# Expert matrices split by VectorE and transposed by DMA inside the attention loop

## What was changed

1. At the end of items 40 to 59 of the loop VectorE splits one 128x512 matrix into float16 high and low parts, a cast and a subtraction in SBUF: eight `w_out`, eight `w_in`, then `w1` and `w2` of layer 1's experts 0 and 1. DMA transposes the parts of `w_out`, `w1` and `w2` in the loop. The first six `w_in` parts lie in the space that `xn` and others use later, so VectorE's normalising waits for two products.
2. After the loop TensorE has no `w_out` transposes; each expert's product is twelve float16 matmuls in place of four float32 ones, and ScalarE has no copies of them.
3. GpSimd no longer makes low parts of experts 0 and 1 during layer 1's attention, and adds the output bias to `x` (`xb`) after expert 4's low parts, not ahead of the expert loop.
4. ScalarE casts the next expert's matrices after the second half of the GELUs. VectorE splits the first pair of hidden tiles ahead of the second normalising, and `keep_clock(18, 4)` becomes 8 transposes on either side of `norm_T`.

```diff
@@ -19,6 +19,9 @@
 ITEMS = HEADS * B
 PAIR_ITEMS = 2 * B
 E, FF = 8, 512
+W_OUT_ITEM = 40
+W_IN_ITEM = W_OUT_ITEM + 8
+W1_ITEM = W_IN_ITEM + 8
...
-        woT = sb("woT", [P, 2, FT, D])
+        w_outT = mid[:, :, :].rearrange("p e f -> p (e f)").bitcast(F16).rearrange("p (e i f n) -> p e i f n", e=E, i=2, f=FT)
+        w_in_last = sb("w_in_last", [P, 2, 2, FF], F16)
+        early16 = early[:, :].bitcast(F16).rearrange("p (e i n) -> p e i n", e=E - 2, i=2)
...
-        wparts = phl[:, :, :, :].rearrange("p a j n -> p (a j n)")[:, 0:2 * 4 * FF].rearrange("p (s w n) -> p s w n", s=2, w=4)
+        wparts = sb("wparts", [P, 2, 4, FF], F16)
...
+
+        def w_in_part(e, i):
+
+            return early16[:, e, i, :] if e < E - 2 else w_in_last[:, e - E + 2, i, :]
+
+        def w_out_part(e, i):
+
+            return wparts[:, e // 2 % 2, 2 * (e % 2) + i, :]
...
+
+            def w_out_T(e):
+
+                sp.wait_ge(w_out_parts_ready, e + 1)
+                src = wparts[:, e // 2 % 2, 2 * (e % 2):2 * (e % 2) + 2, :].rearrange("p i n -> p (i n)")
+                sp.dma_start_transpose(w_outT[:, e, :, :, :].rearrange("p i f n -> p (i f) n"), src).then_inc(w_outT_landed[e % 4], 16)
+
+            def expert_T(e, w):
+
+                if e < 2:
+                    sp.wait_ge(first_w_parts_ready, 2 * e + w + 1)
+                else:
+                    sp.wait_ge(expert_w_low_ready, 2 * e + w - 3)
+                    sp.wait_ge((up_made, down_made)[w], ((e - 1) * 2 * FT, (e - 1) * 4)[w])
+                v = slice(2 * w, 2 * w + 2)
+                sp.dma_start_transpose(wT[:, e % 2, v, :].rearrange("p w (i d) -> p (w i) d", d=D),
+                                       wparts[:, e % 2, v, :].rearrange("p w n -> p (w n)")
+                                       ).then_inc((expert_w1T_landed, expert_w2T_landed)[w][e % 2], 16)
@@ -324,28 +357,23 @@
                     half_in((n - B - 1) // 2, (n - B - 1) % 2)
                 if B + 2 * E < n <= B + 4 * E:
                     half_out((n - B - 2 * E - 1) // 2, (n - B - 2 * E - 1) % 2)
-                e = n - (ITEMS - 8)
+                e = n - W_IN_ITEM
                 if e in (0, 1):
                     load(sp, w1n[:, e, :, :], w1_v[:, e, :, :], w1_loaded[e])
                     load(sp, w2n[:, e, :], w2_v[:, e, :], w2_loaded[e])
+                if W_OUT_ITEM < n <= W_OUT_ITEM + E:
+                    w_out_T(n - W_OUT_ITEM - 1)
+                if W1_ITEM < n <= W1_ITEM + 4:
+                    expert_T(*divmod(n - W1_ITEM - 1, 2))
...
+            for e in range(E):
                 if e >= 2:
-                    sp.wait_ge((up_made, down_made)[w], ((e - 1) * 2 * FT, (e - 1) * 4)[w])
-                v = slice(2 * w, 2 * w + 2)
-                sp.dma_start_transpose(wT[:, e % 2, v, :].rearrange("p w (i d) -> p (w i) d", d=D),
-                                       wparts[:, e % 2, v, :].rearrange("p w n -> p (w n)")
-                                       ).then_inc((expert_w1T_landed, expert_w2T_landed)[w][e % 2], 16)
-
-            for e in range(E):
-                expert_T(e, 0)
-                expert_T(e, 1)
+                    expert_T(e, 0)
+                    expert_T(e, 1)
...
+                    pool.wait_ge(expert_w_high_ready, 2 * e + w - 3)
                     pool.tensor_tensor(wparts[:, e % 2, 2 * w + 1, :], src, wparts[:, e % 2, 2 * w, :],
                                        ALU.subtract).then_inc(expert_w_low_ready, 1)
 
-            low_weights(0)
-            low_weights(1)
             for c in range(2):
                 rsqrt_half(c, norm_var_ready, 3 + c, norm_rstd_ready)
-            pool.wait_ge(x1_ready, NT)
-            pool.tensor_tensor(xb[:, :, :], x_cur[:, :, :], rows1[:, 3, :].unsqueeze(1).broadcast_to([P, NT, D]),
-                               ALU.add).then_inc(xb_ready, 1)
             for e in range(2, E):
                 low_weights(e)
+                if e == 4:
+                    pool.wait_ge(x1_ready, NT)
+                    pool.tensor_tensor(xb[:, :, :], x_cur[:, :, :], rows1[:, 3, :].unsqueeze(1).broadcast_to([P, NT, D]),
...
-                    if e < 2:
-                        for j in range(QT):
-                            for i in range(2):
-                                act.wait_ge(probsT_landed[j][i], 16 * (ITEMS // 2))
-                    else:
-                        act.wait_ge((expert_w1T_landed, expert_w2T_landed)[w][e % 2], 16 * (e // 2))
+                    act.wait_ge((expert_w1T_landed, expert_w2T_landed)[w][e % 2], 16 * (e // 2))
                     nc.scalar.copy(wparts[:, e % 2, 2 * w, :], src).then_inc(expert_w_high_ready, 1)
-            def w_out_T(e):
-                act.wait_ge(w_outT_made, e + 1)
-                if e >= 2:
-                    act.wait_ge(moe0_made, e - 1)
-                nc.scalar.copy(woT[:, e % 2, :, :], bank(e % 2).rearrange("p (t n) -> p t n", t=FT)).then_inc(w_outT_copied, 1)
-
-            attended_high(ITEMS - 3)
-            w_out_T(0)
-            w_out_T(1)
-            attended_high(ITEMS - 2)
-            w_out_T(2)
-            w_out_T(3)
-            attended_high(ITEMS - 1)
-            for e in range(4, E):
-                w_out_T(e)
-                if e in (4, 6):
-                    high_weights(e // 2 - 2)
+            for n in range(ITEMS - 3, ITEMS):
+                attended_high(n)
...
+                hidden(e, s, 1)
                 if e + 2 < E:
                     high_weights(e + 2)
-                hidden(e, s, 1)
             for e in range(E):
                 expert(e, e % 2)
...
+
+            def parts(src, high, low, s):
+
+                link(nc.vector.tensor_copy(high, src))
+                nc.vector.tensor_tensor(low, src, high, ALU.subtract).then_inc(s, 1)
...
@@ -870,6 +882,23 @@
                     attended_low(n - LAG)
                 if n > LAG:
                     accumulate(n - LAG - 1)
+                if W_OUT_ITEM <= n < W_IN_ITEM:
+                    e = n - W_OUT_ITEM
+                    dve.wait_ge(w_out_loaded, 32 * E)
+                    if e >= 4:
+                        dve.wait_ge(w_outT_landed[e % 4], 16)
+                    parts(w_out_sb[:, e, :], w_out_part(e, 0), w_out_part(e, 1), w_out_parts_ready)
+                if W_IN_ITEM <= n < W1_ITEM:
+                    e = n - W_IN_ITEM
+                    dve.wait_ge(w_in_loaded, 32 * E)
+                    parts(w_in_sb[:, e, :, :].rearrange("p t d -> p (t d)"), w_in_part(e, 0), w_in_part(e, 1), w_in_parts_ready)
+                if W1_ITEM <= n < W1_ITEM + 4:
+                    e, w = divmod(n - W1_ITEM, 2)
+                    dve.wait_ge((w1_loaded, w2_loaded)[w][e], 16)
+                    for i in (0, 1) if e == 0 else (2, 3):
+                        dve.wait_ge(w_outT_landed[i], 32)
+                    src = (w1n[:, e, :, :].rearrange("p t d -> p (t d)"), w2n[:, e, :])[w]
+                    parts(src, wparts[:, e, 2 * w, :], wparts[:, e, 2 * w + 1, :], first_w_parts_ready)
 
             def half_variances(c, eps, s):
                 variances(4 * c, 4 * c + 4, eps, s)
@@ -896,6 +925,7 @@
                                             ALU.subtract, ALU.mult).then_inc(s, 1)
 
 
+            dve.wait_ge(moe0_made, 2)
             for c in range(2):
                 dve.wait_ge(norm_rstd_ready, c + 1)
                 normalise(c, x_cur, norm_ready)
@@ -1063,10 +1093,10 @@
                     normalise(0, x_cur, norm_ready)
 
 
-            def low_hidden(e, c, static):
+            def low_hidden(e, c, static, pairs=range(0, FT, 2)):
                 if not (static and e == 0):
                     dve.wait_ge(down_made, e * 4 + (2 * c - 2))
-                for pair in range(0, FT, 2):
+                for pair in pairs:
                     dve.wait_ge(gelu_ready, e * 8 + (4 * c + pair + 1))
                     nc.vector.tensor_copy(hh[:, c, pair, :], hf[:, pair, :]).then_inc(units_even_high_ready, 1)
                     for f in (pair, pair + 1):
@@ -1097,7 +1127,7 @@
                 dve.wait_ge(gates_b2_added, c + 1)
 
             def expert(e, s, static=False):
-                low_hidden(e, 0, static)
+                low_hidden(e, 0, static, range(0 if e else 2, FT, 2))
                 if static and s == 0:
                     x_low(1)
                 else:
@@ -1112,6 +1142,7 @@
                 add_expert(e, 0, static and s == 0)
 
             half_variances(1, LN_EPS, norm_var_ready)
+            low_hidden(0, 0, True, (0,))
             dve.wait_ge(norm_rstd_ready, 4)
             normalise(1, x_cur, norm_ready)
             for s in range(2):
@@ -1308,39 +1339,32 @@
                 if n > LAG:
                     project(n - LAG - 1)
 
-            def w_out_T(e):
-                if e >= 2:
-                    pe.wait_ge(w_outT_copied, e - 1)
+            def w_in_out(e):
+
+                dst = bank(2 + e // 4, (e % 4) * D, (e % 4 + 1) * D)
                 for f in range(FT):
```

(67 more changed lines are left out.)

## The program it belongs to

```python
# B=4, SQ=256 tokens, D=128; ctx is 4 x 512 x 128
x = x + _L0_xattn_ref(ctx_1024, _layernorm(x, axis=-1), ...)   # 16 heads, 64 items of (head, batch)
x = x + _L0_ffn_ref(_layernorm(x, axis=-1), w_gate, w_in, w_out)
x = x + _L1_xattn_ref(_layernorm(x, axis=-1), ctx_1024, ...)   # one head, causal over the latents
x = x + _L1_ffn_ref(_layernorm(x, axis=-1), ...)
return x

# inside _L0_ffn_ref, top 2 of 8 gates per token
for e in range(E):                       # w_in[e]: 512 x 128, w_out[e]: 128 x 512
    h = xt @ w_in[e].T
    y = y + gates[:, e:e + 1] * (h @ w_out[e].T)

# inside _L1_ffn_ref
for e in range(n_exp):                   # w1[e]: 512 x 128, w2[e]: 128 x 512
    y = jax.nn.gelu(flat @ w1[e].T + b1[e], approximate=False)
    out = out + (y @ w2[e].T + b2[e]) * cw[:, None]
out = _layernorm(out.reshape(b, s, h) + hidden_states, ...)
```

## Baseline

| what | value |
|---|---|
| time, median of 3 runs | 528.86 us (527.62 to 529.63) |
| profiled execution: its own time, its span | 527.56 us, 525.7 us |
| busy in the span: TensorE / ScalarE / VectorE / GpSimd | 92% / 76% / 73% / 51% |
| in the loop, 160 to 200 us: TensorE / ScalarE / VectorE / GpSimd busy of 40 us | 39.84 / 35.69 / 28.24 / 27.50 us |
| the loop's halves (GpSimd low parts) begun in those 40 us | 17, two for each item |
| DMA share of the 16 engines, 160 to 200 us | 0.90 |
| after the loop, 340 to 360 us: TensorE / ScalarE / VectorE busy of 20 us | 19.11 / 10.33 / 12.53 us |
| four float32 transposes of one `w_out` expert, after the loop | 0.42 us |
| six float16 128x128 matmuls of one projection, first start to last start | 0.28 us |
| VectorE cast of 128x512 float32 in SBUF to float16 (L1071) | 0.41 us |
| granted TensorE clock: 40 to 400, 400 to 430, 430 to 520 us | 1.00, 0.89, 1.00 |

### One profiled run, no edit

How to read it: one execution, slowest core, us unless ns; L and a number is a source line. 1 busy time by engine, 2 the same in 40 slices (tenths; PEclk the granted TensorE clock), 3 DMA queues, 4 the chain that set the end, 5 groups by cost and what they waited for, 6 DMA issues and landing times.

```text
span 525.7 us, 11518 instructions
## 1 busy us (share of the span) xinstructions
PE 482.4 (92%) x4085; PEld 364.7 (69%) x4085; DVE 383.9 (73%) x980; ACT 401.5 (76%) x780; POOL 269.5 (51%) x208
## 2 busy tenths in 40 slices
PE   5768989999999999999999999898879789999993
PEld 4446757777777777777777777794557576676763
DVE  5857656766776776776776777468878669898988
ACT  4898788998998998998998998655635636678772
POOL 4577566766766766776766776513640132111102
PEclk9699999999999999999999999999999979999999
DMA  7678799999998998986997999800061002265101
GB/s 198 142 174 159 149 250 190 186 198 181 198 194 172 191 208 170 184 178 146 164 177 132 181 230 184 171 1 0 3 125 36 2 1 64 66 125 91 41 22 42
DMA packets 244025, 69.97 MB, mean 133 GB/s; under 512 B 225808, under 2 KB 242560, under 8 KB 243968
## 3 DMA queue, kind: packets, MB, share of 16 engines
q1 hardware_dynamic: 242064, 68.57, 64.6%
q10 hardware_dynamic: 1904, 0.66, 0.5%
HBM read 12.58 MB, written 0.52 MB: 25 GB/s over the span
## 4 chain that ended last, share of the span: by engine, by line
PE 62%; DVE 11%; ACT 4%; DMA 3%; issue 3%; POOL 2%; DVEq 0%; ACTq 0%; POOLq 0%
PE ps L1234 16%; PE ps L1252 6%; PE ps L1254 6%; PE ps L1253 6%; DMA ptT<-phl 3%; PE ps L1162 3%; PE ps L1509 2%; PE ps L1511 2%; PE ps L1510 2%; PE ps L1494 2%; PE ps L1496 2%; PE ps L1495 2%; ACT probs L509 1%; PE ps L1323 1%; PE ps L1452 1%
## 5 line engine op out<-in xcount | busy, mean ns | idle before, releaser
L380 POOL TENSOR_TENSOR phl<-probs,phl 128x768 f16<-128x768 f32 x128 | 210.2, 1643 | 100.2 <-ACT phl L517 100.2
L825 DVE TENSOR_REDUCE neg_max<-ps 128x1 f32<-128x768 f32 x128 | 121.8, 952 | 40.4 <-PE ps L1234 40.0
L509 ACT ACTIVATE probs<-ps,neg_max 128x768 f32<-128x768 f32 x128 | 115.7, 904 | 7.6 <-DVE neg_max L825 2.7
L517 ACT CAST phl<-probs 128x768 f16<-128x768 f32 x128 | 106.5, 832 | 8.8 <-DMA ptT<-phl 5.1
L1234 PE MATMUL ps<-kv,qkh 128*128 128x512 f16 (+1 forms) x512 | 105.5, 329 | 6.7 <-ACT qkh L503 3.2
L1252 PE MATMUL ps<-ptT,kv 128*128 128x256 f16 x384 | 104.7, 273 | 3.4 <-issue 2.0
L1253 PE MATMUL ps<-ptT,kv 128*128 128x256 f16 x384 | 104.7, 273 | 0.0
L1254 PE MATMUL ps<-ptT,kv 128*128 128x256 f16 x384 | 104.7, 273 | 0.0
L1234 PEld LDWEIGHTS ps<-kv,qkh 128*128 128x128 f16 x512 | 46.8, 98 | 28.1 <-ACT qkh L503 6.7
L1234 PE MATMUL ps<-kv,qkl 128*128 128x512 f16 (+1 forms) x256 | 63.2, 329 | 0.0
L694 ACT ACTIVATE ptT<-ps,b1c 128x512 f32<-128x512 f32 x64 | 41.1, 684 | 24.1 <-PE ps L1496 13.7
(11 more groups left out here) (182 smaller groups left out, 947.4 us busy)
## 6 DMA issues: line engine op xcount, KB each, us to landing
ptT<-phl SPq DMA_TRANSPOSE x128, 3.4
w_in_sb<-in_L_ffn_w_in SPq DMA_DIRECT2D x16, 128.0 KB, 2.7
mid<-in_L_ffn_w_out SPq DMA_DIRECT2D x16, 128.0 KB, 2.5
w1n<-in_L_ffn_w SPq DMA_DIRECT2D x8, 256.0 KB, 3.1
w2n<-in_L_ffn_w SPq DMA_DIRECT2D x8, 256.0 KB, 3.8
w<-in_L_xattn_Wkv SPq DMA_DIRECT2D x1, 896.0 KB, 7.8
ctx_sb<-in_ctx SPq DMA_DIRECT2D x3, 256.0 KB, 6.6
w<-in_L_xattn_Wq SPq DMA_DIRECT2D x1, 448.0 KB, 3.4
```

The lines of the kernel that those rows point to most:

```text
L380: pool.tensor_tensor(lo, probs[:, j, :], hi, ALU.subtract).then_inc(probs_low_ready, 1)
L509: nc.scalar.activation(probs[:, j, :], S_PS[j][:, 0:NK], ACT.Exp, bias=neg_max[:, j:j + 1], accum_out=den[:, 2 * (n % 8) + j, :]).then_inc ...
L517: nc.scalar.copy(phl[:, n % 2, j, 0:NK], probs[:, j, :]).then_inc(probs_high_ready, 1)
L825: nc.vector.tensor_reduce(neg_max[:, j:j + 1], S_PS[j][:, 0:NK], op=ALU.max, axis=AX.X, negate=True).then_inc(max_ready, 1)
```

## On the chip

The edit cost 0.76% of the run time.

| | time, median | profiled span |
|---|---|---|
| before | 528.7 us (4 runs) | 525.7 us |
| after | 532.91 us (4 runs, 531.17 to 533.79) | 529.3 us |
| ratio | 1.0076, 95% interval 1.0041 to 1.0112: slower by 0.8% | |

The two traces run alike up to item 39 of the loop. The table follows the same events through both of them, by their start.

A forecast was written before the change was run, and what follows sets the result against it. TensorE sets the loop's pace, with VectorE and ScalarE in a ring close behind. From 528.9 us, plus 18 lost in the loop, minus 11.5 given back, about 535 us; range 520 to 546.

The forecast's parts named there:

- The ring: Attention loop: VectorE's maximum, ScalarE's exponential and casts follow in order, so a split before the first maximum costs 0.7 to 1.7 us.
- The slack: Attention loop: ScalarE had waited 0.39 us for TensorE before yh, to be subtracted from each split's cost.
- What GpSimd does to the split: Loop items with splits: subtraction 0.67 us alone, 1.65 beside GpSimd; with a 0.41 us cast, 1.1 to 2.1 an item.
- The loop's sum, 18 us: Twenty loop items at 0.7 to 1.7 us lose 14 to 34 us; 18 taken, as subtractions partly meet GpSimd's pauses.
- What is given back, 11.5 us: Stages after the loop: gains of 4, 2.5 and 4 us, plus 1 us from the GELUs' order.
- After the loop, 4 us were forecast: After the loop: eight transposes go and products shorten, near 6 us of TensorE; 4 count, since normalising then limits.
- 2.5 were forecast: Layer 1's attention normalising: without GpSimd's low parts beside it about 1.4 us, not 3.87, giving 2.5 us.
- 4 were forecast: Ahead of the experts: normalising 1.1 us, not 3.12, first hidden split moved into a wait, fewer idle transposes: 4 us.
- the shorter run: Ahead of layer 1's experts: fewer idle transposes on TensorE, counted within a gain of 4 us, not sized separately.
- 1 us from the GELUs' order: Expert loop: casting the next expert's matrices after the second half of the GELUs gives 1 us.
- The other side: Loop: splits vanish in VectorE's 29% idle time, only gains remain, about 518 us; faster given chance 0.22.
- The DMA queue: Loop: the queue, at a share of 0.90, may add a little to the time; no size given.

The follow-up runs named there:

- the last part of the change alone: Kernel before plus moved bias addition, first hidden tiles split earlier, expert casts after the GELUs' second half, eight idle transposes either side: 525.28 us, ratio 0.9929.

## Review

### Why the change is slower, and where the prediction stood

**The forecast and the measurement.** About 535 us were forecast, from 18 us lost in the loop and 11.5 us given back after it, and 532.9 us were measured. The loop lost 14.0 us, and 10.1 us came back. So the direction and the mechanism of the loss were right, while the loss was put 4.0 us too high and the gain 1.4 us too high; that these two errors partly cancel in the sum is luck.

**The main cause.** Twenty splits of a weight matrix on VectorE, put between the accumulation and the next item's first maximum, make an ordinary item of the attention loop 5.49 us long in place of 4.58. From item 40 to the last item's first maximum, which begins at 344.12 us and not at 330.38, that is 14.0 us. Such splits alone, added to the kernel before without any DMA transpose or other edit, gave the same item of 5.49 us and 540.9 us against 529.4, ratio 1.023. The changed kernel is only 0.8% slower because the rest of the change wins back about 10 us after the loop.

**The ring, and where VectorE's idle time lies.** The forecast said that first maximum, exponential, ScalarE's casts, the attended low part and the accumulation form a ring, a chain that leads from one item's first maximum to the next one's, so that work put ahead of the first maximum lengthens every item though VectorE is idle 29% of the loop. That held. With GpSimd's low parts halved, so that nothing holds VectorE's cast, the item was still 5.32 us: 0.74 us of the 0.91 are this ring, 0.17 us the cast's wait for GpSimd, which the forecast had put on the subtraction.

**The slack.** It was taken as 0.39 us, from one item's wait of ScalarE for TensorE. That item had extra work of the next head pair around it. In the changed kernel the items right after the last split, in which ScalarE does not wait for TensorE, took 4.25 to 4.26 us; an ordinary item before took 4.58, so the slack was 0.33 us and the term 0.06 us too large. A split takes 1.24 us from its start to the next maximum; less 0.33 that makes the 0.91 us measured.

**What GpSimd does to the split.** The forecast let the subtraction grow from 0.67 to as much as 1.65 us beside GpSimd. It took 0.69 us; since it began first, GpSimd's instruction waited instead (2.12 us in place of 1.64). The cast grew, to 0.59 us in 15 of the 20 splits. The split's price of 1.24 us lies in the range of 1.1 to 2.1, by another way than the one given; that the 0.9 us an item came out right is in part luck.

**The loop's sum, 18 us: the term that was mis-sized.** It measured 14.0 us. The loss an item, 18 / 20 = 0.9 us, was right for ordinary items (0.91); the step that failed is to count it twenty times and to take nothing back. The two long items in that stretch, which wait for a new pair's weights, took 6.12 us against 6.25 and so lost nothing, four others lost 0.75 to 0.78 us, and from item 60 to item 63, without splits, the loop ran 1.7 us faster than before.

**What is given back, 11.5 us.** After the loop, 4 us were forecast; the difference between the same events of the two traces falls from 13.74 to 10.20 us, by 3.5 us. Without GpSimd's low parts beside it the normalising of layer 1's attention took 1.13 us and not 3.87, and 2.74 us came back where 2.5 were forecast. Up to the first down matmul another 4.6 us came (7.44 to 2.88), where 4 were forecast. Some 1.6 us of them lie ahead of the transposes of the normalised tokens, since the normalising took 1.11 us and not 3.12 without the bias addition beside it. The other 3.0 us lie between these transposes and the first down matmul: before, TensorE's granted clock fell to 0.50 (1.2 GHz) in a wait of 3.77 us, and 18 idle transposes took 4.05 us at that clock; after, the clock stayed at 1.00 (2.4 GHz) and 8 took 1.04 us. The forecast named the shorter run, not the clock.

**The expert loop.** The last term of what is given back, 1 us from the GELUs' order, was not seen at the end: from the first down matmul on 0.7 us are lost. The trace shows two parts. First 0.7 us come back (the difference falls from 2.88 to 2.19): a pair of VectorE's subtractions that took 3.09 us before, beside the low parts of an expert's matrices, has no counterpart there after the change. Then 1.4 us are lost within 11 us (2.19 to 3.61), where two other pairs take 3.34 and 3.15 us; the first pair runs beside GpSimd's bias addition of 2.54 us, which the change moved there, the second beside the low parts of an expert's matrices. The forecast counted what the bias addition's old place gives back and put its new place at nothing. With the last part of the change alone the kernel took 525.3 us against 529.4, and both long pairs are in its trace; so the net gain of about 3.8 us and the slips belong to that part. Whether the second pair is late because of the first, and what the GELUs' order gives by itself, is not shown.

**The other side.** The strongest way to a faster kernel was that the splits vanish in VectorE's idle time. They do not, and it takes more than another place: with the splits moved between the two maxima, where VectorE had waited for scores, the item stayed at 5.49 us and the time at 531.5 us. There the cast began while GpSimd was at work, took 1.35 us, and a second ring of the same length closed through GpSimd. With the low parts halved as well (part of the result left out) the items went to 4.58 to 4.76 us and one run took 522.6 us. Place and collision both had to go.

**The DMA queue.** The forecast allowed it a little. In the changed kernel its share was 1.07 from 240 to 280 us, with the splits alone 0.70, at the same item and the same 34.95 us of TensorE; so its load added nothing there.

**GpSimd's hold on VectorE.** The Trainium skill, "SBUF — State Buffer", section "Who interferes with whom", says that VectorE and GpSimd share one pair of SBUF ports under an exclusive lock: against a VectorE cast or copy in a two-port mode, whichever starts first has the pair for its whole instruction and the other blocks fully, and a VectorE instruction with two inputs in SBUF contends with a GpSimd instruction that reads SBUF. This case's traces agree in the main: with the split between the maxima, the cast that began 0.58 us into GpSimd's instruction ended 0.29 us after it, and the subtraction that began first lengthened GpSimd's by 0.49 us. In which mode the cast ran no trace shows.

### What to carry to other kernels

Idle time of an engine in a loop is only free at the place where it waits: before adding work there, follow the chain through the other engines from the added instruction back to itself, and compare its length with the item. Then look at what runs on GpSimd at that moment: in this kernel a VectorE cast in SBUF that began during GpSimd's instruction ended some 0.28 us after it, however long it had to wait, and so closed a new ring through GpSimd. Count the loss item by item, since items that wait for something else, and those after the added work, take part of it back.

### What the runs showed of the hardware that was not expected

- VectorE's 128x512 cast in SBUF, 0.42 us alone, took 1.34 to 1.35 us when it began about 0.58 us into GpSimd's 1.64 us subtraction, and ended 0.28 to 0.30 us after it all twenty times; with a GpSimd instruction of 0.92 us it took 0.62 us. VectorE's maximum, which reads PSUM, kept to 0.95 us beside GpSimd.
- Two quite different places of the same work gave the same item of 5.49 us, by two different rings. An unchanged time after a move does not show that the place was without effect.
- In layer 1's first expert, before the change, TensorE had been busy from 416 to 419 us at a granted clock of 1.00 (2.4 GHz); the clock fell to 0.50 (1.2 GHz) within the 3.77 us wait that followed, and 18 idle transposes took 4.05 us, 0.225 us each. After the change the wait was 1.33 us between two groups of 8, the clock stayed at 1.00, and 8 took 1.04 us, 0.13 us each.
